# A recommendation tower with nine tables looked up by matmul instead of ten, and seventeen gathered

**Trace summary.** The page is one execution under the profiler, slowest core; times in us unless marked ns, Lnnn a source line. Parts: engine busy times, 40 slices in busy tenths (PEclk is TensorE's granted clock), DMA queues, the critical chain, the costliest instruction groups (busy, mean ns, idle before and its releaser), DMA issues.

```text
span 399.8 us, 10049 instructions
## 1 busy us (share of the span) xinstructions
PE 351.0 (88%) x4320; PEld 331.8 (83%) x4320; DVE 252.5 (63%) x284; ACT 177.8 (44%) x317; POOL 252.8 (63%) x264
## 2 busy tenths in 40 slices
PE   1547738998999899998999899999999899989847
PEld 1547737998989898998989898999999898989645
DVE  3688575696729863695549762986469564972211
ACT  2464233444445534545445444553354544445313
POOL 6787787777777777777777777777777772000000
PEclk9998859999999999999999999999999999999969
DMA  7984512441244113412253124422352123000210
GB/s 185 230 228 149 156 41 56 125 106 53 56 124 107 51 53 88 140 54 53 56 143 88 53 56 123 107 53 54 74 145 53 53 55 106 26 2 3 71 39 0
DMA packets 21480, 34.13 MB, mean 85 GB/s; under 512 B 8261, under 2 KB 15005, under 8 KB 21437
## 3 DMA queue, kind: packets, MB, share of 16 engines
q1 hardware_dynamic: 13245, 16.70, 16.0%
q0 software_dynamic: 8192, 16.79, 16.0%
HBM read 27.93 MB, written 5.55 MB: 84 GB/s over the span
## 4 chain that ended last, share of the span: by engine, by line
PE 75%; DMA 8%; DVE 8%; ACT 4%; SPq 3%; issue 2%; DVEq 0%; ACTq 0%
PE turned L583 17%; PE turned L584 16%; PE grams L648 13%; PE layer L601 7%; PE layer L603 6%; PE layer L602 6%; DMA arena<-tbl 5%; PE turned L564 5%; DVE hot L461 3%; PE layer L637 2%; DVE pairs_lo L493 2%; ACT xt L369 2%; PE layer L554 2%; ACT tab_hi L340 1%; DMA arena<-w_pairs 1%
## 5 line engine op out<-in xcount | busy, mean ns | idle before, releaser
L331 POOL DMA_INDIRECT emb<-tbl,idx x256 | 251.9, 984 | 79.1 <-issue 77.1
L583 PE MATMUL turned<-hot,tab_hi 125*128 125x256 f32 x656 | 171.2, 298 | 18.6 <-DVE hot L461 17.7
L584 PE MATMUL turned<-hot,tab_lo 125*128 125x256 f32 x656 | 165.1, 289 | 0.0
L583 PEld LDWEIGHTS turned<-hot,tab_hi 125*128 125x128 f32 x656 | 129.3, 197 | 21.4 <-ACT xt L369 12.3
L369 ACT ACTIVATE xt<-turned 128x256 f32<-128x256 f32 (+1 forms) x152 | 98.5, 697 | 107.8 <-PE turned L584 102.8
L461 DVE TENSOR_TENSOR hot<-layer,row_f 125x1024 fp32r<-125x1024 f32 (+1 forms) x104 | 117.4, 1175 | 35.1 <-PE turned L584 35.1
L584 PEld LDWEIGHTS turned<-hot,tab_lo 125*128 125x128 f32 x656 | 129.8, 198 | 0.0
L461 DVE TENSOR_TENSOR hot<-id_bank,row_f 125x1024 fp32r<-125x1024 f32 x64 | 74.6, 1217 | 26.1 <-PE id_bank L554 24.5
L648 PE MATMUL grams<-xt 128*53 128x52 f32 x2048 | 57.0, 214 | 1.4 <-DVE arena L485 1.4
L648 PEld LDWEIGHTS grams<-xt 128*53 128x53 f32 x2048 | 53.0, 129 | 5.5 <-DVE arena L485 1.6
L564 PE MATMUL turned<-ident,emb 128*128 128x128 f32 x256 | 39.6, 278 | 13.7 <-DMA emb<-tbl,idx 13.7
(11 more groups left out here) (48 smaller groups left out, 286.9 us busy)
## 6 DMA issues: line engine op xcount, KB each, us to landing
scratch<-arena SPq DMA_DIRECT2D x32, 169.0 KB
emb<-tbl,idx POOLq DMA_INDIRECT x256, 2.6
arena<-tbl SPq DMA_DIRECT2D x9, 448.0 KB
bot_in<-bottom SPq DMA_DIRECT2D x8, 128.0 KB, 3.1
arena<-scratch SPq DMA_DIRECT2D x8, 78.0 KB
arena<-scratch SPq DMA_DIRECT2D x8, 72.0 KB
arena<-tbl SPq DMA_DIRECT2D x1, 560.0 KB
arena<-w_top SPq DMA_DIRECT2D x1, 512.0 KB, 4.1
```

What stands on the lines that cost most here:

```text
L331: pool.indirect_dma_start(emb[:, slot, i, :], None, tables[e], bass.IndirectOffsetOnAxis(ap=idx[:, tile, e:e + 1], axis=0),).then_inc(gath ...
L583: nc.tensor.matmul(out, tab_hi[:, part], one, start=(c == 0), stop=False)
L584: last = nc.tensor.matmul(out, tab_lo[:, part], one, start=False, stop=(c == CH[t] - 1))
```

**Old kernel.**

| what | value |
|---|---|
| time, median of three runs | 401.67 us (401.53 to 403.11) |
| profiled execution, its own time | 401.59 us |
| span of that execution | 399.8 us |
| TensorE matmul busy | 351.0 us (88%) |
| VectorE busy | 252.5 us (63%) |
| GpSimd busy | 252.8 us (63%) |
| ScalarE busy | 177.8 us (44%) |
| mean granted TensorE clock | 0.97 of full speed |

**Task.**

```python
e = jnp.stack([tbl_0[ids[:, 0]], tbl_1[ids[:, 1]],
...
    tbl_25[ids[:, 25]]], axis=1)
all_emb = jnp.concatenate([bottom_output[:, None, :], embeddings], axis=1)
gram = jnp.einsum('bfd,bgd->bfg', all_emb, all_emb)
z = gram[:, _TRIU_I, _TRIU_J]
h = jnp.concatenate([z, r_bottom_output], axis=1)
h = jnp.maximum(h @ W_top1 + b_top1, 0.0)
h = jnp.maximum(h @ W_top2 + b_top2, 0.0)
y = h @ W_top3
```

**Change tried.** The table with 1,250 rows that was looked up is gathered, so nine tables are looked up and seventeen gathered. Sixteen gathered tables go by the ring as before. The rows of the seventeenth have a buffer of their own for two units (`emb_last`); GpSimd issues its two gathers of a unit ahead of the unit's others. TensorE transposes them behind the bottom rows into the same bank, and one ScalarE copy of 512 columns writes both places of `xt`.

```diff
-LOOKED_UP = 10
+LOOKED_UP = 9
...
-    assert GROUPS_A_TILE * FB == G
+    assert GROUPS_A_TILE * FB + 1 == G
...
+        emb_last = sb("emb_last", [P, 2, HALVES, D], f32)
...
+        last_in = [sem(f"last_in{s}") for s in range(2)]
...
             for tile in range(TILES):
...
+                if tile % HALVES == 0:
+                    u = tile // HALVES
+                    if u >= 2:
+                        pool.wait_ge(bottom_turned, u - 1)
+                    for h in range(HALVES):
+                        pool.indirect_dma_start(
+                            emb_last[:, u % 2, h, :], None, tables[G - 1],
+                            bass.IndirectOffsetOnAxis(ap=idx[:, tile + h, G - 1:G], axis=0),
+                        ).then_inc(last_in[u % 2], 16)
...
                 elif kind == "bottom":
                     act.wait_ge(bottom_turned, u + 1)
-                    dst, src = xt[:, :, 0], src[:, 0:UNIT]
+                    dst = xt[:, :, 0:E:G].rearrange("p b e -> p e b")
+                    src = src.rearrange("p (e b) -> p e b", e=2)
...
             def turn_bottom(u, bank):
                 pe.wait_ge(bottom_in[u % 2], (u // 2 + 1) * 16)
                 for h in range(HALVES):
-                    last = nc.tensor.transpose(bank[:, h * P:(h + 1) * P], bot_in[:, u % 2, h, :], ident[:, :])
+                    nc.tensor.transpose(bank[:, h * P:(h + 1) * P], bot_in[:, u % 2, h, :], ident[:, :])
+                pe.wait_ge(last_in[u % 2], (u // 2 + 1) * HALVES * 16)
+                for h in range(HALVES):
+                    last = nc.tensor.transpose(bank[:, UNIT + h * P:UNIT + (h + 1) * P], emb_last[:, u % 2, h, :],
+                                               ident[:, :])
                 last.then_inc(bottom_turned, 1)
```

**Outcome.** Change in run time: -1.1%.

The kernel with the change takes 397.33 us (median of four runs, 396.74 to 398.04) against 401.6 us (also four runs), a ratio of 0.989 with a 95% interval of 0.9857 to 0.9924: 1.1% faster. The profiled execution was the slowest of the four: its span is 396.2 us (the others 394.9 to 395.5) and its mean granted clock 0.952.

The account below looks back on a forecast made before the run. The bound was to pass from TensorE to GpSimd's gather queue in mid-kernel: last transposes at 354.2 to 355.1 us, 40 us behind them, span 394.6, plus 1.8 beyond the span and half a microsecond of waits: 397.0 us (394.5 to 400.5).

Parts of the forecast that it names:

- Where the last transposes come: Near the kernel's end: the last gathered transposes cannot start before about 354.2 to 355.1 us, against 360.1 before.
- The sum: GpSimd's queue: sixteen added gathers at 1.24 us, 19.9 us, move the last gather's start from 331.7 to 351.6 us.
- TensorE's own saving: TensorE over eight units: twenty matmuls fewer, two transposes more per unit; net about 2.2 us per unit, nearly 18 us.
- That step: VectorE in mid-kernel: it sheds three one-hot pieces, taken as not on the path; no saving counted.
- What follows the last transposes: The end of the kernel, behind the last gathered transposes: the remaining 40 us stay unchanged.
- waits at the last transposes: Small waits at the last gathered transposes: half a microsecond added to the time.
- The route to a slower kernel that was named: Last unit's Gram products and layers partly at lower clock behind gather waits: 8 us more, about 404; slower overall 0.07.

**Why the prediction was right, and where its terms were off.**

It was forecast that taking ten chunks of a table (twenty matmuls in each unit) off TensorE and putting sixteen gathers on GpSimd would hand the end of the kernel from TensorE to GpSimd's queue, and that only about 5 of some 18 us would come through: 397.0 us. Measured were 397.33 us, down from 401.6.

**The main cause, shown.** After the change GpSimd's queue of 272 gathers sets the end of the kernel. With the added gathers replaced by a plain load of fixed rows that GpSimd does not issue (so the ids of that table are left out), the kernel took 376.7 us, 20.6 us less than the change as made. With each added gather issued twice it took 417.0 us, 19.6 us more than the change as made. So taking the lookups off TensorE was worth about 25 us (401.8 to 376.7), and the sixteen gathers took some 20 us of that back. The same sixteen gathers put into the kernel before cost next to nothing: 402.25 us against 401.77, a ratio of 1.0023 (1.0000 to 1.0047). So a gather costs 1.2 to 1.3 us where GpSimd's queue ends last, and next to nothing where TensorE does.

**Where the last transposes come: right.** The sum put the start of the last gather at 351.6 us and the last transposes at 354.2 to 355.1. The trace after has 351.7 and 354.6, the latter 5.5 us earlier than the 360.1 of the kernel before.

**TensorE's own saving: mis-sized, without harm.** It was put at 2.2 us per unit, nearly 18 us in all, with the one-hot pieces that VectorE sheds taken as off the path in mid-kernel. That step failed. Before the change TensorE waited 1.1 us in each unit for the removed table's own one-hots, which VectorE wrote late, behind its work on the pairs. The wait went with them: 7.6 us between 80 and 358 us before, none after. With the added gathers replaced by the plain load a unit took 39.81 us against 43.55, so 3.74 us less, and the last transposes came at 334.5 us, not at 342. The rows of one unit account for nearly all of it: before the change the removed lookup took 3.8 us there, 1.2 us lost in the wait, which the sum left out, and 2.6 us for the twenty matmuls, which it put at 2.4. In the change as made the difference does not show, since the queue of gathers ends later than either. It mattered only for the run with the plain load, which came out 6 us below what was expected of it.

**What follows the last transposes: not unchanged.** The forecast left it unchanged, at 40 us. In the profiled execution it took 41.6 us, where it took 39.7 before. There TensorE waited 2.56 us for the last gather and was then granted 0.69 and 0.74 of its clock, on average, in the next two stretches of 3 us. The same 256-column matmuls started 0.21 us apart, the pace of the 1.2 GHz level, where 0.12 us is that of 2.4 GHz. With twenty matmuls that nothing reads put into that wait the clock stayed at full level, and the 1.5 us between the last transposes and the last Gram products came back. The remaining 0.4 us lies behind the last Gram products, a part that took 27.9 us before and up to 29.4 us in the runs, with no cause shown. For waits at the last transposes the forecast had added half a microsecond. The route to a slower kernel that was named, a lower clock behind the waits, is thus real, but it was priced at 8 us and measured 1.5. (The 8 and 5 tenths that were cited for it stand in the fifth and sixth slices of the page before, not in the fourth and fifth.) The Trainium skill, "TensorE: Matmul & The Clock Gate", section "What's actually happening", describes the two levels, 1.2 and 2.4 GHz, and a grant that follows how busy the engine has been; the two pitches here agree with the two levels.

**How much of the close number is chance.** In the profiled execution the two parts, 354.6 and 41.6 us, with the 1.8 us that an execution takes beyond its span, make the 398.0 us that it measured, a microsecond over the forecast. It was the slowest of the four. That the median came within 0.4 us of the forecast, nearer than the terms did, is in part luck.

**What the queue is made of.** A gather lands 2.5 us after its issue, but the next one starts 1.25 us after it, 0.94 us of work and 0.30 us of issue. The transfers overlap; the issuing engine does not. The Trainium skill, "DMA: Bandwidth & Descriptors", section "Latency and other measured facts", gives about 1 us to the first byte of a DMA from GpSimd, for making its descriptors; the 0.94 us of GpSimd's work on a gather is of that size, though no trace here shows the first byte. The Trainium skill, "GPSIMD Engine Reference", section "Key points", says that indirect DMAs can go by no other engine; in the runs here GpSimd issued every one, and no other way was tried.

**What to carry to other kernels.**

When work moves from the limiting engine to one that runs beside it without waiting, add up the second engine's queue from its first start to its last and compare the two ends; the gain stops where they cross. Here sixteen gathers of 1.25 us took 20 us of the 28 us by which the last gather ran ahead of its transposes, while TensorE by itself moved 25.6 us forward (360.1 to 334.5). And read the waits of the limiting engine by unit, since a small wait repeated in each unit can be part of what the removed work gives back: here 1.1 to 1.2 us of 3.74.

**What the runs showed of the hardware.**

A wait of about 2.5 us lowered TensorE's clock in some places and not in others. After the change it fell behind the waits that ended at 140 us (2.55 us long; 0.52 granted in the 3 us that followed), at 269 us (2.70 us; 0.63) and at 354 us (2.56 us; 0.69). It stayed at 1.00 behind the wait that ended at 226 us (2.46 us). With the added gathers issued twice, the last wait was 2.47 us long, and the clock behind it stayed at 1.00. What decides it is not shown.

Sixteen more indirect gathers beside a TensorE that was busy nearly all the time lengthened the execution by at most 0.5% (a ratio of 1.0023, 1.0000 to 1.0047).
